# Local attention in tiles of 64 rows by 32 columns: one head per matmul instead of a zero-padded pair

### What does this kernel compute?

```python
x = L0_attn_x                      # (8, 256, 128)
xn = layernorm(x)
x = x + block_attention(xn) + stack(xn)

def stack(x):                      # 6 layers
    for i in range(6):
        x = attn_layer(shift_tokens(x), Wqkv[i], q_scale[i], k_scale[i], Wo[i]) + x
        x = ffn_layer(shift_tokens(x), ...) + x       # layernorm, GELU gate, 128 -> 2*341 -> 128

def attn_layer(x, Wqkv, qs, ksc, Wo):                 # 16 heads of 64
    q, k, v = split_heads(x @ Wqkv)
    q = rotary(l2norm(q) * qs); k = rotary(l2norm(k) * ksc)
    out = local_attention(q, k, v)                    # windows of 32, each sees itself and the one before
    return merge_heads(out) @ Wo
```

### What was edited?

Keys and values are no longer padded with zeros. A score or mix matmul now covers one head: 64 contracted rows, 32 stationary columns, 64 moving columns. The even head of a pair uses rows 0 to 63 and PSUM bank 0, the odd head rows 64 to 127 and bank 1. Each of the two banks holds scores in its first half and mixes in its second half, so the waits before a mask and a mix now name the last reader of either kind. The key copy is one instruction of 128 partitions instead of two of 64. The initial clearing of `k2`, and of all but one slot of `v2`, is gone. The rotary angles and the scales of Q and K come from one packed array in two transfers per kind (first layer, other layers), and the first attention's mask and bias rows in one. The order of the work is changed on all engines, with orders of their own for the first two and last units.

```diff
-        k2 = sb("k2", [P, 2, 2, 2, TILES * PAIRS * 2, WINDOW])
+        kT = sb("kT", [P, 2, 2, TILES * PAIRS * 2, WINDOW])
-        v2 = sb("v2", [P, WINDOWS, 2, 2, HALF // 2])
+        v2 = sb("v2", [P, WINDOWS, 2, HALF // 2])
-        score_bank, mix_bank, ffn_bank, stat_bank = (bank(n) for n in ("score", "mix", "ffn", "stats"))
+        attn_banks = ctx.enter_context(nc.psum_tensor("attn", [P, 2, 512], F32))
+        ffn_bank, stat_bank = bank("ffn"), bank("stats")
+        SCORES, MIXES = slice(0, HALF // 2), slice(HALF // 2, HALF)
...
+        def head_rows(e):
+            return slice(e * DIM_HEAD, (e + 1) * DIM_HEAD)
+        def of_bank(ap):
+            return ap.rearrange("q e (p d) -> q e p d", d=DIM_HEAD)
+        def bank_order(ap):
+            return ap.rearrange("q (p e d) -> q e p d", e=2, d=DIM_HEAD)
...
# loads
-                        sp.dma_start(scales[:, i, 0:1], v[0:1].partition_broadcast(P)).then_inc(loaded_rotary[i], 16)
-                        sp.dma_start(rotary[:, i], rotary_d[:, i]).then_inc(loaded_rotary[i], 16)
+                        sp.dma_start(rotary[:, i, 0:ANGLES + DIM_HEAD], rotary_d[:, i, 0:ANGLES + DIM_HEAD]).then_inc(loaded_rotary[i], 16)
-            sp.dma_start(blocks[:, :], blocks_d).then_inc(loaded_first, 16)
-            sp.dma_start(bv[:, :], bv_d.partition_broadcast(P)).then_inc(loaded_first, 16)
+            sp.dma_start(rows0[:, :, :], rows_d).then_inc(loaded_rows, 16)
...
# ScalarE, key_out
-                    act.wait_ge(k2_zeroed[h], 1)
-                    for par in range(2):
-                        rows = slice(par * DIM_HEAD, (par + 1) * DIM_HEAD)
-                        nc.scalar.activation(
-                            by_window(k2[rows, h, par])[:, t * 2 * PAIRS:(t + 1) * 2 * PAIRS],
-                            turn_bank[0][rows, :].rearrange("p (n o k) -> p n o k", o=2, k=WINDOW),
-                            COPY).then_inc(k2_ready[h], 1)
+                    nc.scalar.activation(by_window(kT[:, h])[:, t * 2 * PAIRS:(t + 1) * 2 * PAIRS],
+                                         turn_bank[0][:, :].rearrange("p (n o k) -> p n o k", o=2, k=WINDOW),
+                                         COPY).then_inc(kT_ready[h], 1)
...
-            zero_values(range(V2_POOL + V2_EARLY, WINDOWS))
...
# VectorE, below_peak (peaks and normalise likewise)
-                    nc.vector.tensor_tensor(heads(probs[:, h]), heads(score_bank[:, :]), by_head(peak[:, h]),
+                    nc.vector.tensor_tensor(bank_order(probs[:, h]), of_bank(attn_banks[:, :, SCORES]),
+                                            peak[:, h].rearrange("q (e p o) -> q e p o", e=2, o=1).broadcast_to(
+                                                [P, 2, PAIRS, DIM_HEAD]),
                                             ALU.subtract).then_inc(shifted[h], 1)
...
-            nc.vector.memset(k2[:, 0], 0.0).then_inc(k2_zeroed[0], 1)
...
# TensorE
+            def attended(u, h, i):
+                if live(u):
+                    pe.wait_ge((shifted, normed)[i - PROBS][h], u + 1)
...
-            def mask(u, h):
+            def mask(u, h, after):
...
-                    wait_chunk_before(pe, shifted, u, h)
+                    attended(*after)
...
-                    nc.tensor.matmul(score_bank[:, :], ident16[:, :], windows16[:, u % TILES].rearrange("p h j -> p (h j)"),
-                                     start=True, stop=False, skip_group_check=True)
+                    for e in range(2):
+                        nc.tensor.matmul(attn_banks[:, e, SCORES], ident16[:, :],
+                                         windows16[:, u % TILES].rearrange("p h j -> p (h j)"),
+                                         start=True, stop=False, skip_group_check=True)
...
                 for p in range(PAIRS):
-                    for w in range(TWIN):
-                        rows = slice(w * WINDOW, (w + 1) * WINDOW)
-                        last = nc.tensor.matmul(score_bank[rows, p * P:(p + 1) * P], qT[:, h, p, rows],
-                                                window_keys(t, w, h, p),
-                                                start=False, stop=True, skip_group_check=True)
+                    for e in range(2):
+                        for w in range(TWIN):
+                            rows = slice(w * WINDOW, (w + 1) * WINDOW)
+                            last = nc.tensor.matmul(attn_banks[rows, e, p * DIM_HEAD:(p + 1) * DIM_HEAD],
+                                                    qT[head_rows(e), h, p, rows], window_keys(t, w, h, p)[head_rows(e)],
+                                                    start=False, stop=True, skip_group_check=True)
...
-            def mix(u, h):
+            def mix(u, h, after):
...
-                wait_chunk_before(pe, normed, u, h)
+                attended(*after)
                 for p in range(PAIRS):
-                    for w in range(TWIN):
-                        rows = slice(w * WINDOW, (w + 1) * WINDOW)
-                        last = nc.tensor.matmul(mix_bank[rows, p * P:(p + 1) * P], pT[:, h, p, rows],
-                                                v2[:, t * TWIN + w, :, h, p * DIM_HEAD:(p + 1) * DIM_HEAD],
-                                                start=True, stop=True, skip_group_check=True)
+                    at = HALF // 2 + p * DIM_HEAD
+                    for e in range(2):
+                        for w in range(TWIN):
+                            rows = slice(w * WINDOW, (w + 1) * WINDOW)
+                            last = nc.tensor.matmul(attn_banks[rows, e, at:at + DIM_HEAD], pT[head_rows(e), h, p, rows],
+                                                    v2[head_rows(e), t * TWIN + w, h, p * DIM_HEAD:(p + 1) * DIM_HEAD],
+                                                    start=True, stop=True, skip_group_check=True)
...
# TensorE, order of the steady state (from the middle of a unit)
                 score(s - 1, 0)
                 narrow(s - 2, 0)
-                turn_queries(s - 1, 1, (s - 1, 0, Q))
+                turn_keys(s - 1, 1, (s - 1, 0, Q))
                 narrow(s - 2, 1)
                 narrow(s - 2, 2)
-                mask(s - 1, 1)
-                turn_keys(s - 1, 1, (s - 1, 1, Q))
+                mask(s - 1, 1, (s - 1, 0, PROBS))
+                turn_queries(s - 1, 1, (s - 1, 1, K))
                 project(s, 0, K, (s - 1, 0, V))
                 turn_probs(s - 1, 0, (s - 2, 1, MIXED))
                 score(s - 1, 1)
                 project(s, 0, Q, (s - 1, 1, V))
-                mix(s - 1, 0)
-                mask(s, 0)
+                mix(s - 1, 0, (s - 1, 1, PROBS))
                 turn_probs(s - 1, 1, (s - 1, 0, PROBS))
                 project(s, 1, K, (s, 0, K))
-                mix(s - 1, 1)
+                mix(s - 1, 1, (s - 1, 0, MIXED))
                 turn_mixed(s - 1, 0, (s - 1, 1, PROBS))
                 project(s, 1, Q, (s, 0, Q))
                 turn_mixed(s - 1, 1, (s - 1, 0, MIXED))
                 project_out(s - 1, 0)
+                mask(s, 0, (s - 1, 1, MIXED))
+                project_out(s - 1, 1)
+                project(s, 0, V, (s, 1, K))
...
```

More of the change, by code:

```diff
@@ L30 @@
 NF = -(-MLP // P)
+ANGLES = TILES * 3 * DIM_HEAD // 2
 PART = -(-MLP // NF)
@@ L69, in shape_constants, with first_mask @@
     tables = np.stack([np.concatenate(t, -1) for t in ((ck, -sk, sk), (cq, -sq, sq))], 1)
-    rotary = tables.reshape(TILES, P, 2, 3 * DIM_HEAD // 2).transpose(1, 2, 0, 3)
+    return tables.reshape(TILES, P, 2, 3 * DIM_HEAD // 2).transpose(1, 2, 0, 3)
+def first_mask():
+    b = np.arange(P) // BLOCK
+    return np.where(b[:, None] == b[None, :], 0.0, MASKED)
+def shape_constants():
+    f = np.float32
     r, j = np.arange(P)[:, None], np.arange(2 * WINDOW)[None, :]
@@ L347, in _ @@
             load_w2(0)
-            for i, v in enumerate((ks_d, qs_d)):
-                sp.dma_start(scales[:, i, 1:DEPTH], v[1:DEPTH].partition_broadcast(P)).then_inc(loaded_scales, 16)
+            for i in (K, Q):
+                sp.dma_start(rotary[:, i, ANGLES + DIM_HEAD:], rotary_d[:, i, ANGLES + DIM_HEAD:]).then_inc(loaded_scales, 16)
             for u in range(UNITS):
@@ L472, in _ @@
                                         ALU.pow).then_inc(rstd0_ready, 1)
-            for i in (K, Q):
-                pool.wait_ge(loaded_rotary[i], ROTARY)
+            for i in (Q, K):
+                pool.wait_ge(loaded_rotary[i], 16)
                 for part in (*COSINES, *SINES):
@@ L680, in _ @@
             square(0, 0, K)
+            square(0, 1, Q)
+            copy_queries(0, 1)
+            square(0, 1, K)
             first_windows()
-            copy_queries(0, 1)
-            square(0, 1, Q)
-            square(0, 1, K)
             first_biased()
             value_out(0, 0)
+            value_out(0, 1)
+            key_out(0, 0)
+            query_out(0, 0)
+            square(1, 0, Q)
             first_exp()
-            key_out(0, 0)
-            value_out(0, 1)
```

(198 more changed lines are left out.)

285 lines of the change are left out of this document (116 added, 169 removed).

### Where does the old version spend its time?

How to read it: one execution, slowest core, us unless ns; L and a number is a source line. 1 busy time by engine, 2 the same in 40 slices (tenths; PEclk the granted TensorE clock), 3 DMA queues, 4 the chain that set the end, 5 groups by cost and what they waited for, 6 DMA issues and landing times.

```text
span 279.0 us, 7592 instructions; the slowest of 8 cores (276.7 to 279.0 us)
## 1 busy us (share of the span) xinstructions
PE 258.2 (93%) x2632; PEld 174.6 (63%) x2632; DVE 216.9 (78%) x561; ACT 193.8 (69%) x354; POOL 164.2 (59%) x182
## 2 busy tenths in 40 slices
PE   7599989999999999999999999999999999799696
PEld 6245666676666667567567576577576566467474
DVE  4279888897897897897897897897897797885633
ACT  6346748769786777777768768768768758567641
POOL 8357946448658558467467467467468565447000
PEclk9689999999999999999999999999999999999999
DMA  4960570741740641633623724703714802301400
GB/s 123 250 179 0 127 215 4 160 165 32 169 143 22 135 173 40 155 149 68 176 84 83 175 88 93 220 14 80 204 60 96 226 7 61 93 2 33 103 11 12
DMA packets 18327, 29.51 MB, mean 106 GB/s; under 512 B 3312, under 2 KB 5616, under 8 KB 18288
## 3 DMA queue, kind: packets, MB, share of 16 engines
q1 hardware_dynamic: 17856, 28.85, 38.8%
q10 hardware_dynamic: 432, 0.16, 0.2%
HBM read 17.07 MB, written 0.13 MB: 62 GB/s over the span
## 4 chain that ended last, share of the span: by engine, by line
PE 44%; DVE 21%; issue 14%; ACT 10%; POOL 5%; DMA 3%; SPq 1%; DVEq 1%; ACTq 0%; POOLq 0%
PE proj L1304 18%; PE turn L1290 9%; PE score L1351 5%; DVE on L925 4%; ACT sq L551 3%; DMA wqkv<-in_Wqkv_dram 3%; ACT L621 3%; PE turn L1490 2%; DVE rcos L866 2%; PE mix L1380 2%; POOL qkr L434 2%; DVE rsin L875 2%; PE stats L1424 2%; DVE den L910 2%; POOL rcos L427 2%
## 5 line engine op out<-in xcount | busy, mean ns | idle before, releaser
L1304 PE MATMUL proj<-wqkv,x_attn 128*128 128x512 f32 x144 | 78.9, 632 | 5.6 <-DMA wqkv<-in_Wqkv_dram 3.4
L427 POOL TENSOR_TENSOR rcos<-rcos,rsin 128x512 f32<-128x512 f32 x24 | 30.5, 1270 | 27.2 <-DVE rsin L875 23.4
L443 POOL TENSOR_TENSOR rsin<-q_raw,tables 128x512 f32<-128x512 f32 x24 | 30.5, 1272 | 22.7 <-ACT q_raw L558 22.7
L866 DVE TENSOR_TENSOR rcos<-proj,tables 128x512 f32<-128x512 f32 x48 | 32.9, 687 | 12.7 <-PE proj L1304 12.0
L551 ACT ACTIVATE sq<-proj 128x512 f32<-128x512 f32 x48 | 28.5, 598 | 15.9 <-DVE rsin L875 7.5
L450 POOL TENSOR_TENSOR rcos<-rcos,rsin 128x512 f32<-128x512 f32 x24 | 30.5, 1273 | 11.4 <-DVE root_h L836 9.7
L457 POOL TENSOR_TENSOR qkr<-rcos,rnorm 128x512 f32<-128x512 f32 x24 | 25.1, 1045 | 17.9 <-DVE rnorm L845 11.5
L581 ACT ACTIVATE k<-turn 64x512 f32<-64x512 f32 x48 | 28.3, 590 | 6.5 <-PE turn L1290 5.8
L1380 PEld LDWEIGHTS mix<-v,pT 128*32 128x32 f32 x768 | 19.8, 109 | 18.7 <-issue 9.6
L852 DVE TENSOR_REDUCE ssum<-sq 128x16 f32<-128x1024 f32 x24 | 29.2, 1218 | 2.5 <-issue 1.4
L1304 PEld LDWEIGHTS proj<-wqkv,x_attn 128*128 128x128 f32 x144 | 22.3, 193 | 13.9 <-issue 12.7
(11 more groups left out here) (116 smaller groups left out, 468.3 us busy)
## 6 DMA issues: line engine op xcount, KB each, us to landing
wqkv<-in_Wqkv_dram SPq DMA_DIRECT2D x36, 256.0 KB, 4.1
v<-vn SPq DMA_DIRECT2D x72, 128.0 KB, 2.4
wo<-in_Wo_dram SPq DMA_DIRECT2D x12, 256.0 KB, 4.4
v<-vn SPq DMA_DIRECT2D x36, 64.0 KB, 2.0
w<-in_W_dram SPq DMA_DIRECT2D x6, 342.0 KB, 4.8
w<-in_W_dram SPq DMA_DIRECT2D x6, 192.0 KB, 4.4
rotary<-in_rotary_dram SPq DMA_DIRECT2D x2, 96.0 KB, 7.6
wT<-in_wqkvT_dram SPq DMA_DIRECT2D x1, 192.0 KB, 6.2
```

Of the source, the lines that this page charges most:

```text
L427: nc.gpsimd.tensor_tensor(rcos[:, h, K], rcos[:, h, K], rsin[:, h, K], ALU.add).then_inc(k_added[h], 1)
L443: nc.gpsimd.tensor_tensor(halves(rsin[:, h, Q]), halves(q_raw[:, h])[:, :, ::-1, :], rotary_table(u, Q, 1), ALU.mult).then_inc(q_rotated_s ...
L866: nc.vector.tensor_tensor(halves(rcos[:, h, i]), halves(proj_bank[i][:, :]), rotary_table(u, i, 0), ALU.mult).then_inc(rotated_cos[i][h], 1)
L1304: nc.tensor.matmul(proj_bank[h if i == V else i][:, :], x_attn[:, tokens(u)], wqkv[:, layer(u) % 2, h, i], start=True, stop=True).then_inc ...
```

### What were the times without the change?

| | before |
|---|---|
| time, median of 3 runs | 280.43 us (279.73 to 280.8) |
| profiled execution, time | 280.82 us |
| profiled execution, span of the slowest core | 279.0 us (cores 276.7 to 279.0) |
| TensorE matmuls, busy | 258.2 us, 93%, 2632 records |
| TensorE weight loads, busy | 174.6 us, 63%, 2632 records |
| VectorE, busy | 216.9 us, 78% |
| ScalarE, busy | 193.8 us, 69% |
| GpSimd, busy | 164.2 us, 59% |
| score matmuls / mix matmuls, busy | 25.9 us / 25.9 us, 768 records each |
| HBM read | 17.07 MB |

### What did the forecast say?

TensorE was taken as busiest (216 of 226 us) but with only 44% of the chain of waits, so savings return in part; 6 + 2 + 3 + 1.5 - 2 = 10.5 us gave 270 us, 8 times in 10 between 258 and 288.

### What happened to the run time?

The edit cost 2.4% of the run time.

| | before | after |
|---|---|---|
| time, median | 280.43 us (279.73 to 280.8) | 287.79 us (286.07 to 300.9) |
| ratio to before | | 1.0242, 95% interval 1.0204 to 1.028 |
| spans of the eight cores (profiled execution) | 276.7 to 279.0 us | 276.0 to 284.9 us |
| spans, median of the cores | 277.9 us | 279.9 us |

What follows compares the result with a forecast made beforehand.

Steps and rivals of the forecast that it cites:

- the 10.5 us of the forecast: Whole kernel: 6 us scores and mixes, 2 behind TensorE, 3 key copies, 1.5 start, less 2 lost.
- The phases of scores and mixes: TensorE, 48 phases: each from 1.08 to 0.75 us, 16 us less work, of which 6 us counted on the chain.
- The wait of a mix for the other half's subtraction: Half 0's mix waits for half 1's maximum and subtraction, mostly hidden; 2 us lost, with the second mask matmul.
- The start: Start of the kernel: cleared buffers and a smaller set of loads, counted as 1.5 us saved.
- The feared other side: Weight loads one by one at the present pace: 1.62 us a phase, 26 us more, ending near 293 us; slower 0.24.

### Why was the prediction wrong?

Forecast were 270 us, faster; measured were 287.79 us against 280.43, a ratio of 1.0242 (1.0204 to 1.028).

**The main cause, which the forecast left out: the changed kernel outruns its own instruction stream.** The forecast counted matmuls by the columns that they stream, and the arrival of their instructions stands in its sum at nothing, without a reason. The change takes TensorE's matmul records from 2632 to 4182, and its blocks of 16 KB from 22 to 33. In the mixes a block of about 256 instructions lasts some 3 us (128 for each of two phases, a few transposes and a projection between). Beside a burst of weight loads a block can come too late; in unit 5 all eight cores stood still for 2.2 to 5.2 us within one phase until the block came, and the granted clock fell to 1.2 GHz for 3.4 or 6.8 us. Unit 0 has a second such gap. With the weight loads of layers 1 to 5 taken away (one row of each kept, every layer computing with the weights of layer 0) the changed kernel took 278.5 us instead of 287.8, and the kernel before 281.2 us, no less than with them. The trace has the loss where the gap is: from the end of one unit's output projection to the next, unit 5 took 24.6 us on the median core, against 20.5 before and 20.8 without the loads. With dummy instructions put into the stream the gap left its place on all cores and opened elsewhere, each time when the engine had started 443 or 444 records more than 256 for each block that had landed before the awaited one. The time was expected to fall there and did not (289.6 and 290.0 us); the traces show other phases hit in its place.

The Trainium skill, page "Runtime: NRT & Kernel Launch", section "Instruction fetch mechanics", says that instructions are refilled in blocks of 16 KiB over a DMA queue of the sequencer's own and that crossing a block is mostly hidden. The blocks are seen here (0.54 MB in 33); before the change no gap of TensorE over 0.5 us began at that count, after it two a core did.

**The second cause, also left out: V is copied too late.** The new order of ScalarE puts the GELU table load (1.28 us) ahead of both copies of V in the steady state, and the scores and mixes come earlier. The eight moves of V leave one by one in 6.3 us, and in the unit looked at the mix could go on only 8.8 us after the copies; before, 8.7 us passed until the mix and sufficed. The mixes waited 4.2 to 7.4 us a core for V, 1.0 to 2.9 us before, and the wait of 1.8 to 2.6 us in the last unit was followed by half clock on all cores. With ScalarE's order changed alone, the table load ahead of the mixed copies again and V copied as soon as it is projected, the waits for V were back at 1.4 to 2.9 us and the ratio was 1.0054 (1.0016 to 1.0092) instead of 1.0242. The last unit, which had taken 21.8 us on the median core against 19.4 before, took 18.7.

**The two together, and what the change is worth without them.** Ratios to the kernel before:

| | with the weight loads | without those of layers 1 to 5 |
|---|---|---|
| changed kernel | 1.0242 | 0.9899 |
| with V copied early | 1.0054 | 0.9715 (0.9669 to 0.976) |

The loads cost 3.4% in either row, the order of V 1.9% and 1.8% in either column, so within their intervals (0.3 to 0.5 points each) the two add up: -2.85% + 3.4% + 1.9% = 2.4%. What is left without both, 2.85% or 8 us of 281.5, stands against the 10.5 us of the forecast. That the two are near is luck. In the traces, where the median core gains 9.9 us, the first unit gives 4.4 us, for which the forecast had 1.5; units 1 to 9 together give 2.6 us, where it had 0.7 us a unit; and the last two units give 2.9 us with orders of their own, for which it had no term.

**The terms of that sum.** The phases of scores and mixes were to fall from 1.08 to 0.75 us; they fell to 0.86 us at the full clock, so 48 of them save 10.6 us of TensorE and not 16. By the Trainium skill, page "TensorEngine Tiling (Array Packing)", section "Instruction Overhead", a matmul has about 60 cycles of overhead however few its columns; for 64 records one after another at 2.4 GHz I estimate 1.6 us from it, and the measured 0.86 us for eight tiles side by side lie below that. A unit in the steady state was to become about 0.7 us shorter and went from 20.5 to 20.2 us. The wait of a mix for the other half's subtraction, which the shared PSUM banks bring, was to be hidden mostly behind a projection of 1.1 us; 0.55 us of it showed in most units, and the masks waited up to 0.6 us more. The start was put at 1.5 us; with both causes taken away the first unit's output projection ended 36.5 us after the first matmul (median of the cores) instead of 40.8, so 4.4 us. Which part of the start gives them was not separated.

**The feared other side did not happen.** The forecast's way to a slower kernel, weight loads going one by one at the old pace, would have made a phase 1.62 us; 64 loads took 0.70 us, less than the 0.81 us of 32 before.

**What stays open.** How the 443 records come about was not found out, nor when a block is asked for and why it comes so late in a burst; other blocks landed in the middle of one. A kernel with all its weights loaded, but at other times, was not tried, nor was the wait on the banks measured by itself, nor the new order of the other engines. The runs without loads show that the loads are needed for the loss; the traces show that the late blocks are how.

### What carries over to other kernels?

Cutting matmuls into smaller tiles buys time on the array with instructions: count the instructions in the densest stretch as well, and look at what the DMA engines carry at that time. A gap called issue in the middle of a phase, at the same instruction on every core, can be a late instruction block: look for a packet of the instruction queue that landed shortly before the engine went on. A gap called issue at the first instruction of a phase can be a transfer that landed just before it, as V in the kernel before. When a stage gets shorter or the order is redone, take the transfers that feed its next step (here eight moves, some 8 us) and see whether their slack is still there.

### What did the runs show of the hardware that was not expected?

- TensorE's instructions came in packets of 16 KB, about 256 records. Beside bursts of weight loads (DMA share 0.70 over the 10.5 us ahead of the longest gap) the engine ran dry, always 443 or 444 records past those of the blocks landed before the one it was waiting for, and went on 0.9 to 1.6 us after the late block had landed.
- Standstills of 1.8 to 5.2 us of TensorE were often, not always, followed by 3.4 or 6.8 us at the lower clock, also far behind the start: about 10 to 20 us of it on each core of the changed kernel, none behind the start of the kernel before until the filler at its end.
- 64 matmul records of 64 rows by 32 columns and 64 moving columns took 0.86 us, against 1.08 us for 32 records of twice the rows and columns: a fifth less, not half.
